# Separate waits for the first loads, and another order of the work before the first window, in an attention and clustering kernel

**Profiler page.** The page is one execution under the profiler, slowest core; times in us unless marked ns, Lnnn a source line. Parts: engine busy times, 40 slices in busy tenths (PEclk is TensorE's granted clock), DMA queues, the critical chain, the costliest instruction groups (busy, mean ns, idle before and its releaser), DMA issues.

```text
span 5129.0 us, 84258 instructions
## 1 busy us (share of the span) xinstructions
PE 4870.6 (95%) x22265; PEld 2703.1 (53%) x22265; DVE 3363.0 (66%) x5895; ACT 2391.5 (47%) x4855; POOL 3498.8 (68%) x1556
## 2 busy tenths in 40 slices
PE   6999999999999999999999999999999999999987
PEld 3455555455554555545555555555555555555545
DVE  4767676676766666666666666666676576766753
ACT  2545444454544544445454454544545444454442
POOL 1887676677766676766767667667767676767671
PEclk8999999999999999999999999999999999999998
DMA  3221121212112121122111212112121211212100
GB/s 99 59 56 42 52 59 30 65 38 66 49 32 64 41 66 48 26 65 51 55 48 29 79 34 61 42 53 55 34 65 38 68 48 32 63 42 61 32 25 13
DMA packets 118530, 254.86 MB, mean 50 GB/s; under 512 B 35200, under 2 KB 39936, under 8 KB 118016
## 3 DMA queue, kind: packets, MB, share of 16 engines
q1 hardware_dynamic: 118016, 248.88, 18.6%
HBM read 71.01 MB, written 25.17 MB: 19 GB/s over the span
## 4 chain that ended last, share of the span: by engine, by line
PE 79%; DVE 9%; issue 6%; ACT 2%; SPq 1%; POOL 1%; DMA 1%; DVEq 0%; ACTq 0%; POOLq 0%
PE bank L674 13%; PE bank L456 12%; PE bank L659 12%; PE bank L463 10%; PE bank L610 5%; PE bank L588 5%; PE bank L469 5%; PE bank L616 3%; DVE mx L911 3%; PE bank L646 2%; PE bank L634 2%; PE bank L621 2%; PE bank L628 2%; PE bank L566 1%; PE bank L635 1%
## 5 line engine op out<-in xcount | busy, mean ns | idle before, releaser
L1222 POOL TENSOR_TENSOR psums<-psums,prob 128x1024 f32<-128x1024 f32 x1152 | 2701.4, 2369 | 623.9 <-ACT prob L826 616.7
L911 DVE TENSOR_REDUCE mx<-bank 128x1 f32<-128x512 f32 x3072 | 1988.8, 676 | 723.3 <-PE bank L456 676.6
L826 ACT ACTIVATE prob<-bank 128x512 f32<-128x512 f32 x3072 | 1626.0, 604 | 676.8 <-PE bank L659 592.9
L456 PE MATMUL bank<-ks,qs 96*128 96x512 f32 x3072 | 1388.7, 454 | 63.0 <-DVE mx L911 38.7
L659 PE MATMUL bank<-qs,ks 98*128 98x512 f32 x3072 | 1393.4, 454 | 39.2 <-ACT prob L826 31.5
L1222 POOL TENSOR_TENSOR psums<-prob 128x1024 f32<-128x1024 f32 x192 | 453.7, 2385 | 856.4 <-PE bank L566 776.3
L674 PE MATMUL bank<-prob,vt 128*32 128x512 f32 x6144 | 849.7, 626 | 0.0
L456 PEld LDWEIGHTS bank<-ks,qs 96*128 96x128 f32 x3072 | 595.1, 194 | 467.9 <-issue 167.3
L659 PEld LDWEIGHTS bank<-qs,ks 98*128 98x128 f32 x3072 | 590.3, 192 | 323.3 <-ACT prob L826 123.4
L463 PE MATMUL bank<-xn,wqkv 128*128 128x512 f32 x1152 | 552.0, 616 | 29.6 <-DVE mx L911 25.7
L463 PEld LDWEIGHTS bank<-xn,wqkv 128*128 128x128 f32 x1152 | 215.3, 196 | 322.0 <-issue 238.4
(11 more groups left out here) (116 smaller groups left out, 3831.2 us busy)
## 6 DMA issues: line engine op xcount, KB each, us to landing
ks<-kst SPq DMA_DIRECT2D x576, 128.0 KB, 2.3
qs<-qst SPq DMA_DIRECT2D x1152, 64.0 KB, 2.0
xc<-x SPq DMA_DIRECT2D x75, 512.0 KB, 3.6
xr<-x SPq DMA_DIRECT2D x51, 512.0 KB, 4.6
y<-xr SPq DMA_DIRECT2D x48, 512.0 KB, 3.6
qs<-nmp SPq DMA_DIRECT2D x192, 8.0 KB, 1.9
wqkv<-qkv_t SPq DMA_DIRECT2D x1, 1728.0 KB, 10.3
cst<-consts SPq DMA_DIRECT2D x1, 604.5 KB, 6.5
```

What stands on the lines that cost most here:

```text
L456: return mm(out, qs[0:96, half_buf, h, qt * P:qt * P + P], ks[0:96, buf, h, kh * 512:kh * 512 + 512], start=True, stop=True)
L826: nc.scalar.activation(prob[:, (2 * S + h // 2) % 6, (h % 2) * 512:(h % 2) * 512 + 512], score[(4 * S + h) % 3][:, :], ACT.Exp, scale=SCAL ...
L911: return v.tensor_reduce(mx[:, half, i, m % 2:m % 2 + 1], out[:, :], AX.X, ALU.max)
L1222: nc.gpsimd.tensor_tensor(psums[:, p, :], so_far, prob[:, (2 * S + p) % 6, :], ALU.add).then_inc(sum_done, 1)
```

**Starting point.**

| what | value |
|---|---|
| median of three runs | 5133.26 us (5128.05 to 5137.53) |
| profiled execution: time, span | 5130.83 us, 5129.0 us |
| mean granted TensorE clock | 0.971 of full speed |
| busy share: PE, DVE, ACT, POOL | 95%, 66%, 47%, 68% |
| chain that ended last: PE, DVE, issue | 79%, 9%, 6% |
| a DMA of the stacks: from issue to next issue | 0.63 us |
| wqkv (1728 KB): issue to landing | 10.3 us |
| last small load (beta): issue to landing | 4.8 us |

**Reference program.**

```python
# layer 0
xt  = gn(x).reshape(B, C, N).transpose(0, 2, 1)
q, k, v = split(einsum('bnc,oc->bno', xt, qkv_w))      # 12 heads x 32
attn = softmax(einsum('bhnd,bhmd->bhnm', q, k) * SCALE)
x = x + proj(einsum('bhnm,bhmd->bhnd', attn, v)) + proj_b
# layer 1
f, v = Wf @ gn(x) + bf, Wv @ gn(x) + bv                # folded in 2 x 2 quarters
sim = sigmoid(beta + alpha * cos(centres(f), f)) * one_hot(argmax)
agg = (sim @ v + centres(v)) / (sim.sum(-1) + 1)
x = x + Wp @ (sim.T @ agg) + bp
```

**Patch.** The loads of sample 0 get a semaphore for each 128 channels, `consts` and `wqkv` one each, and `wqkv` comes as three DMAs; the other constants are issued once `wqkv` has landed. VectorE waits for them after `gs2`. PRE_WORK is put in another order.

```diff
+def woven(kind, items, other, every):
+    out, other = [], list(other)
+    for n, i in enumerate(items):
+        out.append((kind, i))
+        if n % every == every - 1 and other:
+            out.append(other.pop(0))
+    return out + other
-PRE_WORK = ([("bT", 0), ("bw", 0), ("gs1", 0), ("gs2", 0), ("qk", 0), ("qk", 1), ("qk", 2)] + [("v8", t) for t in range(4)]
-            + [("qk", 3)] + [("v8", t) for t in range(4, 8)] + [("max", m) for m in range(32)] + [("nm", 0)]
-            + [("max", m) for m in range(4 * (STEPS - MAX1))] + [("qk", 4), ("qk", 5), ("qk", 6)])
+PRE_WORK = ([("gs1", 0), ("gs2", 0), ("qk", 0), ("qk", 1), ("qk", 2)] + [("v8", t) for t in range(3)] + [("bT", 0), ("bw", 0)]
+            + woven("max", range(24), [("v8", t) for t in range(3, 8)], 4) + [("qk", 3)]
+            + woven("max", range(24, 32), [("qk", 4), ("qk", 5)], 4) + [("nm", 0)]
+            + [("max", m) for m in range(4 * (STEPS - MAX1))] + [("qk", 6)])
 # SyncE
-                sp.dma_start(xr[:, k, :], x[0, k * P:k * P + P, :]).then_inc(r_in, 16)
-            sp.dma_start(cst[:, :], consts).then_inc(const_in, 16)
-            for t, src in ((wqkv, qkv_t), (wproj, proj_t), (wf, wf_t), (wv, wv_t), (wp, wp_t)):
+                sp.dma_start(xr[:, k, :], x[0, k * P:k * P + P, :]).then_inc(first_in[k], 16)
+            sp.dma_start(cst[:, :], consts).then_inc(cst_in, 16)
+            for k in range(KC):
+                sp.dma_start(wqkv[:, k, :], qkv_t[k * P:k * P + P, :]).then_inc(wqkv_in, 16)
+            sp.wait_ge(wqkv_in, 16 * KC)
+            for t, src in ((wp, wp_t), (wproj, proj_t), (wf, wf_t), (wv, wv_t)):
 # TensorE
-            pe.wait_ge(const_in, 16 * 18)
-            pe.wait_ge(const_done, 1)
+            pe.wait_ge(cst_in, 16)
...
                 if kind == "bT":
+                    pe.wait_ge(const_in, 16 * 16)
+                    pe.wait_ge(const_done, 1)
...
                 elif kind == "qk":
-                    pe.wait_ge(xn_ready, KC)
+                    if a == 0:
+                        pe.wait_ge(wqkv_in, 16 * KC)
+                        pe.wait_ge(xn_ready, KC)
 # ScalarE
-                    if a == 4:
+                    if a == 6:
                         for h in range(HPG):
                             act.wait_ge(stack1[h], 48)
 # VectorE
-            dve.wait_ge(const_in, 16 * 18)
-            link(v.tensor_scalar(cols[:, 9:11], cols[:, 9:11], -1.0, None, ALU.mult))
-            v.tensor_tensor(agg, agg, mask_hm, ALU.mult).then_inc(const_done, 1)
-            dve.wait_ge(r_in, 16 * KC)
             for k in range(KC):
+                dve.wait_ge(first_in[k], 16)
                 for half in range(2):
                     last = v.bn_stats(st6[:, k, half, :], xr[:, k, half * 512:half * 512 + 512])
...
                     dve.sem_inc(sc0_ready, 1)
+                    dve.wait_ge(const_in, 16 * 16)
+                    link(v.tensor_scalar(cols[:, 9:11], cols[:, 9:11], -1.0, None, ALU.mult))
+                    v.tensor_tensor(agg, agg, mask_hm, ALU.mult).then_inc(const_done, 1)
 # GpSimd
-            pool.wait_ge(const_in, 16 * 18)
+            pool.wait_ge(cst_in, 16)
```

More of the change, by code:

```diff
@@ L303, in conv_kernel @@
         score, work, obank = bank[0:3], bank[3:7], bank[7]
-        const_in = sem("const_in")
+        cst_in, wqkv_in, const_in = sem("cst_in"), sem("wqkv_in"), sem("const_in")
         const_done = sem("const_done")
+        first_in = [sem(f"first_in_{k}") for k in range(KC)]
         r_in = sem("r_in")
@@ L499, in _ @@
                 elif kind == "bw":
-                    pe.wait_ge(freed_act, 1)
+                    pe.wait_ge(freed_act, sum(k in SCALAR for k, _ in PRE_WORK[:i]))
                     for k in range(KC):
@@ L1028, in use @@
                         if a == 0:
-                            dve.wait_ge(r_in, win.count(48, 48))
+                            dve.wait_ge(r_in, win.count(48, 0))
                         o = xr[:, oc, half * 512:half * 512 + 512]
```

**After the run.** The kernel now needs 0.5% less time.

The changed kernel takes 5103.3 us (median of five runs, 5098.0 to 5116.5) against 5133.3 us: ratio 0.995, 95% interval 0.9931 to 0.9969, which is 16 to 35 us. The profiled execution took 5103.3 us with a span of 5101.5 us, 27.5 us shorter than before.

A forecast was written before the change was run, and what follows sets the result against it. The prediction took the kernel to be bound by TensorE in the loop, so only the first window's start could gain: 14 + 8 = 22 us, and 5133 - 22 = 5111 us, with a range of 5102 to 5121.

The forecast's parts named there:

- First term, the loads: Before the loop: statistics wait only for x, starting at 9.5 us instead of 22.5; projections start at 21 us, 14 us earlier.
- the bT/bw product: Small product between the statistics and gs1 before the change, said to hold that chain for about 1 us more.
- Second term, the order: Before the loop: five value tiles and two projections, 16 us of TensorE work, run beside VectorE's row maxima; net gain 8 us.
- about 3: In the woven row maxima: four maxima and a value tile take about 3 us by TensorE and 2.4 by VectorE.
- Everything behind should move with it: From the first window on: all that follows shifts with that window's start, from 102.35 us to about 80 us.
- The way to a slower time: In the loop: TensorE's granted clock falls from 0.97 to 0.96, costing near 50 us, about 5160 us; chance of slower 0.02.

The follow-up runs named there:

- the first comparison: The changed kernel as first measured against the kernel before: median 5103.3 us against 5133.3 us, ratio 0.995.
- the second (19 to 33 us): The changed kernel, unaltered, measured again against the kernel before: median 5103.7 us against 5130.6 us, ratio 0.9949.

**Why the prediction was right, and where its sizes were off.**

**The main cause.** The change gains because the first window of the loop starts 19.6 us earlier (its first score at 82.75 instead of 102.35 us), and the rest of the program follows it. With the changed kernel put off by idle memsets until its first score stood at 103.67 us, it took 5129.4 us, ratio 1.0 to the kernel before (0.9991 to 1.0009). The forecast of 5111 us (5102 to 5121) rested on this, and the measured 5103.3 us lies just inside, near the lower end: 5133.3 less the 19.6 us of start would be 5113.7 us, and the rest came from elsewhere, as told below.

**First term, the loads: 14 us forecast, 13.4 measured.** Statistics were to start at 9.5 us (9.44) and projections at 21 us (21.80 instead of 35.23). With the new waits alone and the old order, the first score was 12.7 us earlier and the ratio 0.9976 (0.9966 to 0.9986). The late constants landed at 24.10 us, forecast 26, and held nothing up. Of the 1 us that the forecast gave to the bT/bw product no longer standing in this chain, 0.4 came: with the new order and the old waits the projections started at 34.81 instead of 35.23 us, as the group norm's second small product then took 1.44 us instead of 0.82.

A little was lost again behind that start: the first three projections took 10.80 us instead of 9.39. Their weight loads show how. They come 0.85 us apart up to 27 us, and 0.43 us apart behind it:

```profile
26.20 0.34 PEld L479 LDWEIGHTS bank<-xn,wqkv 128*128 128x128 f32 x1 [0.52 <-issue]
27.05 0.34 PEld L479 LDWEIGHTS bank<-xn,wqkv 128*128 128x128 f32 x1 [0.52 <-issue]
...
29.00 0.19 PEld L479 LDWEIGHTS bank<-xn,wqkv 128*128 128x128 f32 x1 [0.24 <-issue]
29.43 0.19 PEld L479 LDWEIGHTS bank<-xn,wqkv 128*128 128x128 f32 x1 [0.24 <-issue]
```

The Trainium skill, "TensorE: Matmul & The Clock Gate", section "What's actually happening", says that the array runs at 1.2 GHz when it was idle and at 2.4 GHz when it was busy, and that the number of slow matmuls at a start varies from run to run. The trace agrees in the two paces and in the spread: the same three projections took 10.80, 10.48, 10.92, 10.53, 10.22 and 10.12 us in the six traces with the new waits, and 9.39 and 9.59 us in the two with the old. The profile counts a clock of 1.00 for the slow stretch too, but the trace's first clock record stands at 27.5 us, just where the pace doubles. It is not that TensorE had been at work just before in the shorter cases: the 9.59 us are of the kernel with the old waits and the new order, where it had run only the small products of the group norm. And in the kernel before, where it had run bT/bw, the clock had fallen again while it waited for the projections' input (start and end of the stretch, its length, busy time and count of PE, PEld, DVE, ACT and POOL, then PEclk, DMA share, GB/s):

```profile
31.40:35.20 3.80, 0.00 (x0) 0.00 (x0) 0.09 (x1) 3.50 (x3) 0.00 (x0) 0.50 0.00 0
```

What sets the length of the slow stretch, 2.9 us there and 5.7 us in the changed kernel, is not shown.

**Second term, the order: 8 us forecast, 6.2 measured** between the start of the projections and the first score. Of the 1.8 us missing, 1.4 are the slower first projections. With the new order alone the first score was 7.2 us earlier, ratio 0.9983 (0.9972 to 0.9994). The 8 us were one net figure, so its parts can't be judged one by one, but the traces show which weaving paid. The value tiles did: four maxima and a tile take 3.22 us a turn (2.14 of tile and 1.08 of maxima on TensorE), forecast "about 3". Apart they would take 2.4 (VectorE's four maxima) and 2.0 (the tile), so five turns save an estimated 5.8 us. The projections to keys and queries hardly did: a turn with a projection takes 4.86 us. It is a chain over three engines: 2.86 us on TensorE, 0.61 on ScalarE for the high part of the keys or queries, 0.69 on VectorE for their low part and 0.61 for one maximum, because the PSUM banks are taken in turn and each projection waits for the bank of a maximum that stands behind the last projection's low part. With two of the projections put behind the maxima instead, the first score came only 1.6 us later, so of their 5.7 us of TensorE's work weaving hid at most 1.6.

**What comes behind the first score: nothing forecast, about 6 us measured.** This is the term that was mis-sized most. The forecast was 22 us in all; the medians differ by 30.0 us in the first comparison and by 26.9 in the second (19 to 33 us), and the mean spans of all runs, 41 before and 11 changed, by 25.7 us. Behind the first score the means are 5027.1 ± 0.9 us before and 5021.3 ± 1.8 changed. "Everything behind should move with it" held only to this difference, and it worked in the direction of the gain, almost out of the range; that it did not is partly luck.

The saving behind the score is no steady property of the new order: with the same instructions the time there was 5026.2 ± 1.8 us with the change put off by five memsets and 5029.3 ± 2.0 put off by one. In the eight profiled executions it is a matter of TensorE's granted clock. They ran from 5015 to 5038 us behind the score, and had lost 124 to 144 us there to stretches at 1.2 GHz (half of each such stretch); with that taken off, 4890 to 4896 us are left in every one, before and changed alike. Before, 132 us were lost, and in the two traces of the changed kernel 126 and 124. Whether the clock's dips hang on the exact moment of the start, on the order, or are scatter between small sets of runs, these runs do not settle.

**The way to a slower time,** a granted clock of 0.96 instead of 0.97 in the loop, did not come: from 250 to 1000 us it was 0.98 instead of 0.97. Over the whole execution the mean rose from 0.971 to 0.975, and two thirds of this is the preparation itself, where the time lost to the low clock fell from 17 to 3 us. These are two stretches of row maxima, first of the kernel before, then of the changed one:

```profile
66.00:95.00 29.00, 26.60 (x49) 13.17 (x49) 26.66 (x47) 0.49 (x1) 0.00 (x0) 0.56 0.11 26
```

```profile
43.00:60.00 17.00, 17.00 (x53) 9.50 (x54) 13.33 (x22) 2.46 (x5) 0.00 (x0) 1.00 0.31 68
```

The first, with maxima almost alone, was granted 0.56 of full speed, mostly the 1.2 GHz level, and the second, with value tiles between them, 1.00. The maxima lost nothing by it: they took VectorE's 0.60 to 0.62 us each in both cases. The projections behind them did, as long as the low level lasted: in the changed kernel, where it lasted from 75.3 to 82.1 us, the last projection took 4.43 us against 2.84 for a woven one at full clock:

```profile
68.75 2.84 PE L479 MATMUL bank<-xn,wqkv 128*128 128x512 f32 x6
...
78.89 4.43 PE L479 MATMUL bank<-xn,wqkv 128*128 128x512 f32 x6
```

**What to carry to other kernels.**

When a loop behind is bound by one engine, a prologue is worth what its last item comes earlier, and that can be read from one row, the first instruction of the loop, while the loop's own time may scatter by as much as a small change gains (here 5020 to 5029 us in means of 5 to 41 runs); price the prologue as a chain of its own. A wait for all constants together costs the landing of the last small one, so wait for each where it is used. In weaving long items between short ones, follow the ring of buffers through one turn: where the long item's evacuation and the short item's share an engine in a fixed order, the turn is the sum of a chain over the engines and not the larger engine's work.

**What the runs showed of the hardware that was not expected.**

- A stretch in which TensorE counts as busy 26.60 of 29.00 us was granted 0.56 of its clock: there its matmuls were row maxima paced by VectorE at 0.60 us each. With value tiles between them (17.00 of 17.00 us busy) the clock was 1.00.
- The granted clock of a 5.1 ms execution ranged from 0.969 to 0.975 among these kernels, all of whose loops are the same. In the traces, the time behind the first score differed by up to 23 us, and by 6 us once the time lost to the low clock was taken off.
- One memset more at the very start, 4.0 us of delay, moved the mean span by 12 us; five more, 21 us of delay, moved it by 26 us. Delays of this size can be read from the first instruction behind them more exactly than from the time of a 5 ms program, whose single runs here lie up to 22 us apart.
- PEclk reads 1.00 from 22 to 27 us, yet the matmuls of the first projections came 0.85 us apart there, against 0.43 behind it. The trace has no clock record ahead of 27.5 us, so at a start the pace of the matmuls tells the clock, not PEclk. The three projections lost 1.4 us by it against the kernel before.
